# Second attention: when the search for the largest scores starts on each 512-column chunk

**Profiler page.** How to read it: one execution, slowest core, us unless ns; L and a number is a source line. 1 busy time by engine, 2 the same in 40 slices (tenths; PEclk the granted TensorE clock), 3 DMA queues, 4 the chain that set the end, 5 groups by cost and what they waited for, 6 DMA issues and landing times.

```text
span 1170.3 us, 13408 instructions
## 1 busy us (share of the span) xinstructions
PE 859.4 (73%) x4118; PEld 542.7 (46%) x4118; DVE 817.5 (70%) x1574; ACT 547.0 (47%) x940; POOL 501.6 (43%) x366
## 2 busy tenths in 40 slices
PE   6997940178788788788765924899889539566998
PEld 1233420147566566566642212333236225445997
DVE  2467766969999898898964855199994581425665
ACT  1225654627666576676660122245642521134664
POOL 1014434618777687777772260000530300004886
PEclk9995555559999999999996565555558669787999
DMA  7000056000422422514237003000000002900000
GB/s 173 0 18 2 2 75 78 5 2 5 58 31 35 59 31 34 61 22 90 61 96 224 0 0 110 1 0 1 0 0 1 1 0 110 431 16 1 2 1 10
DMA packets 31560, 54.14 MB, mean 46 GB/s; under 512 B 12144, under 2 KB 26224, under 8 KB 29328
## 3 DMA queue, kind: packets, MB, share of 16 engines
q1 hardware_dynamic: 31504, 53.41, 20.5%
HBM read 38.68 MB, written 1.31 MB: 34 GB/s over the span
## 4 chain that ended last, share of the span: by engine, by line
PE 34%; DVE 20%; POOL 19%; issue 17%; DMA 3%; SPq 3%; ACT 2%; DVEq 0%; POOLq 0%; ACTq 0%
POOL prob_lo L1220 17%; DVE y L1634 5%; PE PS L558 5%; PE PS L891 5%; PE PS L798 4%; PE PS L533 4%; PE PS L716 3%; DVE EB L1676 3%; PE PS L905 3%; PE PS L809 2%; SPq L337 2%; DVE m L1638 2%; POOL prod L1231 2%; DMA y<-K_scratch 1%; DVE zT L1640 1%
## 5 line engine op out<-in xcount | busy, mean ns | idle before, releaser
L1220 POOL TENSOR_TENSOR prob_lo<-prob,prob_hi 128x512 fp32r<-128x512 f32 x192 | 273.1, 1448 | 95.1 <-ACT prob L1003 95.1
L607 PE MATMUL PS<-prob_hi,vst 128*33 128x256 f32 x512 | 137.9, 290 | 50.8 <-DVE prob_lo L1444 47.2
L1416 DVE TENSOR_REDUCE mxp<-PS 128x1 f32<-128x1024 f32 x128 | 154.9, 1218 | 27.0 <-PE PS L583 24.9
L1002 ACT ACTIVATE prob_hi<-PS 128x512 fp32r<-128x512 f32 x192 | 117.1, 610 | 120.9 <-PE PS L591 120.7
L1003 ACT ACTIVATE prob<-PS 128x512 f32<-128x512 f32 x256 | 150.1, 623 | 1.5 <-PE PS L591 1.4
L607 PE MATMUL PS<-prob_lo,vst 128*33 128x256 f32 x512 | 136.4, 288 | 0.0
L809 PE MATMUL PS<-k1T,q 32*128 32x512 f32 x128 | 118.6, 1041 | 10.2 <-ACT Asc L1060 9.7
L591 PE MATMUL PS<-qst,kst 128*128 128x256 f32 x512 | 112.3, 302 | 1.1 <-ACT prob L1003 0.9
L1244 POOL TENSOR_TENSOR AM<-AM,EB 128x4096 f32<-128x4096 f32 x4 | 35.4, 8861 | 173.7 <-ACT EB L1085 173.7
L583 PE MATMUL PS<-kst,qst 128*128 128x512 f32 x256 | 91.2, 444 | 21.1 <-DMA kst<-k_lo 19.6
L1444 DVE TENSOR_TENSOR prob_lo<-prob,prob_hi 128x512 fp32r<-128x512 f32 x64 | 104.2, 1628 | 2.2
(11 more groups left out here) (328 smaller groups left out, 1610.0 us busy)
## 6 DMA issues: line engine op xcount, KB each, us to landing
kst<-k_hi SPq DMA_DIRECT2D x32, 256.0 KB, 8.9
gup<-in_gupT_dram SPq DMA_DIRECT2D x4, 2048.0 KB, 23.3
kst<-k_lo SPq DMA_DIRECT2D x16, 256.0 KB, 8.7
down<-in_downT_dram SPq DMA_DIRECT2D x4, 1024.0 KB, 25.3
ctxn<-in_ctx_dram SPq DMA_DIRECT2D x1, 3072.0 KB, 11.5
ctxT<-in_ctxT_dram SPq DMA_DIRECT2D x4, 512.0 KB, 6.1
ctxT<-in_ctxT_dram SPq DMA_DIRECT2D x1, 2048.0 KB, 12.3
w<-in_L_xattn_W_dram SPq DMA_DIRECT2D x2, 1024.0 KB, 6.0
```

The costliest lines, as they stand in the source:

```text
L607: last = nc.tensor.matmul(bank(6 + par)[0:2 * HD + 1, 0:T], vst[:, 2 * j + u, p * 2 + par, :], part[:, j % BUFS, u * T:(u + 1) * T], start ...
L1002: nc.scalar.activation(prob_hi[:, i % BUFS, :], bank(4 + i % 2), ACT.Exp, scale=HD ** -0.5)
L1220: nc.gpsimd.tensor_tensor(prob_lo[:, b, :], prob[:, b, :], prob_hi[:, b, :].bitcast(F32), ALU.subtract).then_inc(S("low_pool"), 1)
L1416: nc.vector.reduce_max(mxp[:, n, s:s + 1], PS[:, 2 * (s % 2):2 * (s % 2) + 2, :].rearrange("p a b -> p (a b)"), AX).then_inc(S("s_free"), 1)
```

**Old kernel.**

- device time, median of 3 runs: 1175.61 us (1174.71 to 1176.8)
- span of the profiled execution, first to last instruction: 1170.3 us
- that execution's own device time: not listed beside the three
- VectorE busy: 817.5 us (70%)
- TensorE matmul busy: 859.4 us (73%)
- ScalarE busy: 547.0 us (47%)
- the 512 MAX8 of line 1634: 65.6 us busy, mean of one 208 ns
- the 64 score copies of line 1060: 36.5 us busy, mean of one 594 ns

**Reference program.**

```python
Q = (x_text @ Wq).reshape(Bb, Tt, H, DH)          # H = 4 heads, DH = 32
K = (x_vision @ Wk).reshape(Bb, Gg, H, DH)        # Gg = 4096
scores = jnp.einsum('bthd,bghd->bhtg', Q, K) / np.sqrt(DH).astype(np.float32)
scores = jnp.where(vision_mask[:, None, None, :], scores, -jnp.inf)
topv, topi = jax.lax.top_k(scores, K_TOP)         # K_TOP = 32
probs = jax.nn.softmax(topv, axis=-1)
attn = jnp.zeros_like(scores).at[bi, hi, ti, topi].set(probs)
attn_mean = attn.mean(axis=1)
...
c_t = jnp.einsum('btg,bgd->btd', attn_mean, V)
```

**Change tried.**

`find` waited once for all eight copies of its unit. Now it waits for the first copy, searches the eight groups of 64 columns that lie in it, waits for the second copy, and so on: eight waits instead of one in each of the eight units.

```diff
             def find(n):
 
                 a, k8 = Asc[:, n % 3, :], m8[:, n % 2, :]
-                dve.wait_ge(S("A_copied"), CH * (n + 1))
                 for c in range(M // PART):
+                    if c % (512 // PART) == 0:
+                        dve.wait_ge(S("A_copied"), CH * n + c * PART // 512 + 1)
                     last = nc.vector.max(cand[:, 8 * c:8 * c + 8], a[:, PART * c:PART * (c + 1)])
                 link(last)
```

**Effect.** The kernel now needs 1.7% more time.

| | before | after |
|---|---|---|
| device time, median of 4 runs | 1175.16 us (1171.56 to 1176.8) | 1195.08 us (1187.46 to 1198.95) |
| ratio | | 1.0167 (95% interval 1.0122 to 1.0212) |
| profiled execution | span 1170.3 us | span 1191.7 us, own time 1193.51 us |
| mean granted clock of TensorE | 0.768 | 0.825 |

In this comparison the kernel with the change is 19.9 us slower. The stage that the change touches is not slower: the work behind it, the second context sum, starts 0.4 us earlier.

A forecast was written before the change was run, and what follows sets the result against it. The prediction took VectorE to bound the stage where the change acts; -0.3 us from the earlier count and +0.5 us for the added waits gave about +0.2 us, so 1175.8 us, range 1173.6 to 1178.4 us.

The forecast's parts named there:

- only the first search waits for copies: Search of unit 0: idle 19.68 us until its last chunk is copied; no later search waits for a copy at all.
- VectorE bounds the stage, almost without a gap from unit to unit: Stage of the change: VectorE's chain of search, weighing and settling was said to run almost without a gap between units.
- the 7.2 us won in the first search turn into a wait for the counting matmul: Unit 0: search ends about 7.2 us earlier, but VectorE then waits in settle(0), as TensorE counts behind unit 1's scores.
- 0.3 us of gain remain: Count of unit 0: VectorE gets it at most about 0.3 us earlier, TensorE's idle 0.33 us before the counting matmul.
- the 49 waits already satisfied cost some 0.5 us: Searches of the seven later units: seven more waits each, at about 0.01 us, some 0.5 us in all.
- The rival that put 0.07 us on each: Later searches: 49 satisfied waits cost 3.4 us, less 0.3, about 1178.7 us; chance of slower by over 0.2%: 0.12.
- behind the first unit all goes on as before: After the wait in settle(0): all later work was said to go on as before, apart from the added waits.

**Why the prediction was wrong, though its first search came out as it said.**

**Main cause.** The 19.9 us measured between the kernels (1175.16 and 1195.08 us) are not a cost that the change carries in every execution. In the traces they lie in TensorE's clock in one later piece of work, the second sum of attention weights times context: with the same instructions it took 29.9 us when the clock was granted at 2.4 GHz (0.93 of full speed in that stretch) and 49.4 us when it stayed at 1.2 GHz (0.50). The kernel with the change, run again on another occasion, once did this sum in 30.0 us and took 1172.54 us in all, while the unchanged kernel took 1171 to 1216 us in 28 executions. Six executions of the changed kernel and 11 of the unchanged one, on one chip, had medians of 1193.35 and 1194.22 us, and the lowest on that chip were 1172.54 and 1171.13 us. With 46 of the 64 matmuls of each of the two sums left out, both kernels had medians of 1144 to 1145 us, 0.1% apart, and each varied by at most 5 us over six executions. That the 20 us go with TensorE's clock in these sums is shown, by record and durations together; what decides in one execution whether the clock rises is not. Of the unchanged kernel no slow execution was traced: its times and its version with the short sums stand for it.

**That only the first search waits for copies** was right. It had 19.68 us of idle time before the change and eight waits with 11.9 us in all after it.

**That VectorE bounds the stage, almost without a gap from unit to unit,** holds only up to the first context sum. Two rows of the kernel before, from VectorE's timeline, show the gaps behind it:

```profile
911.28 4.48 DVE L1676 SCALAR_TENSOR_TENSOR EB<-Asc,m,EB 128x4096 f32<-128x4096 f32 x1 [18.00 <-ACT EB L1069]
922.82 0.17 DVE L1664 COPY small<-PS 1x1 f32<-1x1 f32 x1 [6.49 <-PE PS L821]
```

ScalarE copies the transposes of the first sum before it makes the exponentials that VectorE waits for (18.00 us), and TensorE has the scores of the last unit, and then a counting matmul that VectorE waits for, behind that sum (6.49 us). So the speed of the first sum was on the path of this stage already before the change. Where that sum took 52.2 us instead of 35.1, in the trace with only the first unit's new waits, the two gaps were 30.6 and 15.1 us.

**That the 7.2 us won in the first search turn into a wait for the counting matmul** was right in kind and nearly in size: the first search, with its count, ended at 768.5 instead of 775.5 us, and VectorE then sat idle for 7.05 us until TensorE had finished the scores of the next unit.

**That 0.3 us of gain remain**: it was 0.39 us. From the first scores to the first context sum the unchanged kernel took 131.12 us and the changed one 130.73 us.

**That the 49 waits already satisfied cost some 0.5 us**: they cost nothing that shows. With the new waits in the later units alone this distance was 131.13 us, and the 64 instructions of one search took 8.19 us with one wait and with eight. The rival that put 0.07 us on each, for 1178.7 us, fell with it.

**That behind the first unit all goes on as before** is the step that failed, and with it the range of 1173.6 to 1178.4 us. The order of the work did go on as before; its speed did not. The forecast had one trace to take the clock of all later work from, and three executions within 2.1 us of each other to judge the scatter by. It summed the terms of the search alone, about +0.2 us, and had no term for the two context sums, where the clock can cost 17 to 20 us each: the first took 35.1 us in one trace and 52.2 us in others. By what was measured the sum for the stage was -0.4 us, and a range that covers every execution of the changed kernel reaches to 1199 us (of the unchanged one, to 1216 us), with the chance of "slower" to match.

**What stays open.** Whether the 0.4 us shift makes it rarer that the clock rises. Of 10 executions of the changed kernel one was below 1180 us, of 28 of the unchanged kernel nine were. With only the new waits of the first unit none of 4 was; with the shift taken back two of 4. In the first comparison the split was four against none, and in the later one on a single chip it was 5 of 17 against 1 of 6. These counts don't settle it. In the first comparison three of the four executions of the unchanged kernel had been taken before the change was made, so the two kernels may have been measured on different occasions; in all later series only 5 of 24 of its executions were below 1180 us, so that how often the clock rises seems to differ between occasions, for a reason that no run shows. A trace in which a delay all but put back the old timetable had both sums slow (45.6 and 49.4 us), and a trace with the new timetable had neither, so the shift alone does not decide it.

**What to carry to other kernels.**

A wait that ends earlier gains only as much as the next fixed order allows: here an engine's program had the counting matmul behind another unit's scores, and 7 us became 0.4 us. Before forecasting a small difference, look for long stretches of TensorE work whose speed hangs on the granted clock, take their time at both levels into the range, and don't take the spread from three executions. When a comparison shows a difference, first find the stretch where the traces part; if the instructions there are the same and only the clock differs, run both kernels again on one chip before looking for a mechanism, and shorten that stretch in both kernels to see what the change itself is worth.

**What the runs showed of the hardware.**

- **TensorE's clock can stay at 1.2 GHz through work without a gap.** In the kernel after, TensorE was busy for 29.90 of the 30 us from 954 to 984 us and 19.53 of the next 20, after 16.25 us of idle time, and the granted clock was 0.50 throughout; in the kernel before, with the same idle time and the same work, it rose within 6 us (the transposes at 960.16 us took 0.66 us, not 1.12; 0.93 over the stretch). The Trainium skill, "TensorE: Matmul & The Clock Gate", section "What you observe", has the speed nearly double a few microseconds into sustained matmul activity. The trace of the kernel before agrees; the 49.4 us of the kernel after do not. The same page warns, in the section "Seeing it yourself", that the trace's clock events have been unreliable, and that the clock has been seen stuck low for over 50 us, at a lower ratio than any here. In five of the 16 sums traced, which took 49 to 52 us at 0.50 or 0.51, the durations of the matmuls bear the record out (16 of them in 5.29 us against 3.09).
- **The clock's record can disagree with the durations.** In the kernel after, 32 matmul instructions of 256 columns from 78.80 us on took 572 ns each with the granted clock at 1.00 on record; in the kernel before, the same ones took 340 ns at 1.00 and later ones 579 ns at 0.50. The warning just named fits this.
- **A clock raised beforehand need not last.** After 14.1 us of 512-column float32 matmuls and 2.21 us of idle time the granted clock was 1.00 for the first microsecond of the sum, 0.52 in the next, and 0.51 over the whole sum of 49.0 us.
- **A satisfied wait between short VectorE instructions was free.** 64 MAX8 over 64 columns took 8.19 us with one wait and with eight.
